# Storing the high and low halves in natural layout, and projecting q and k with 64-row matmuls that alternate between the batches

## The chip, the cores and the metric

The kernel runs on one core of one Trainium2 chip. The metric is device microseconds of one execution, the median over several runs. Before the change that median is 579.02 us.

A core has a matrix engine (TensorE, called PE in the profile), a vector engine (DVE), a scalar engine (ACT), a general engine (GpSimd, POOL) and a queue engine (SyncE, SP) that issues transfers. Each runs its own list of instructions in order and waits on semaphores that the others raise.

## The reference: what is computed

There are 32 batches of 64 channels by 512 positions. A layer norm over the positions gives Q; the context gives K and V. One attention and one sparse feed-forward follow, each added back behind a tanh gate:

```python
q = jnp.einsum('oc,bcn->bon', Wq, Q) + bq[None, :, None]
k = jnp.einsum('oc,bcn->bon', Wk, K) + bk[None, :, None]
v = jnp.einsum('oc,bcn->bon', Wv, V) + bv[None, :, None]
energy = jnp.einsum('bcn,bcm->bnm', q, k)
attention = jax.nn.softmax(energy, axis=-1)
out = jnp.einsum('bcm,bnm->bcn', v, attention)
...
inter = xf @ c1_w.T @ c2_w.T
idx = jnp.argmax(blk, axis=-1) + jnp.arange(0, INTER, SPARSITY)
h = jax.nn.relu(jnp.einsum('bkm,bm->bk', w1_g, xf))
out = jnp.einsum('bk,bkm->bm', h, w2_g)
```

Wq and Wk are 32 by 64, Wv is 64 by 64. The argmax must not flip, so nearly every operand is carried as a rounded high half plus a low half that holds the rest.

## The kernel before, in words

Two batches form a **pair** (128 partitions: 64 channels of batch 0, then 64 of batch 1); there are 16 pairs. Two pairs form a **tile** of 256 tokens for the feed-forward; there are 8 tiles.

For each pair: `ctx_high` (ACT, L616) rounds the context to `cs`, `ctx_low` (POOL, L537) subtracts to get its low half; `xn` (ACT), `xn_high` (ACT, L629) and `xn_low` (POOL, L545) do the same for the normalised x in `xs`. Here `xs` and `cs` have two slots, one for each batch. In slot b the high half stands in the 64 partitions in which batch b lives, and the low half in the other 64. So both ACT and POOL do their step as two 64-partition instructions. One 128-row matmul of slot b against a weight that is stacked twice (`wqh`) then sums high and low at once, and a second against `wql` (zero in the other 64 rows) adds the low half of the weight. `proj_q` (L985, L986) and `proj_k` (L994, L995) are four matmuls each, `proj_v` (L1005, L1006) four more. The q and k results of the two batches lie in the two halves of a two-bank PSUM tile (`ring0` or `ring1`, used in turn by `bank`); `q_high`, `k_high` (ACT) and `q_low`, `k_low` (DVE, L797, L804) copy them out. `energy(p, i)` (L1018, i = 0 to 3) makes the scores, `energy_max` (DVE, L830), `energy_exp` (ACT, L662), `p_high` (ACT, L673) and `p_low` (DVE, L840) the weights `ph`, which SP transposes to `pt`. `weigh_high` (L1035) and `weigh_low` (L1045) multiply v with them in pieces of 64 output columns, batch 0 and batch 1 in turn. `rank` (L1057 to L1059), `mask` (L1070, four times, all in the one PSUM tile `psM`) and `pick` (DVE, L892 and L899) find the argmax; SP transposes its result (`turn_mask`). For each tile `up` (L1085 to L1090) and `down` (L1104 to L1106) are the two layers of the feed-forward, 28 steps of each.

The order of the work on each engine is set by tables. `plan()` takes for every step a beat from the table of its pair or tile, adds the pair's or tile's start (`PAIR_AT`, `TILE_AT`), and sorts; `walk()` on each engine issues that engine's steps in that order. Beats are sort keys only: what a step really waits for are its semaphores.

A program prints the functions that the change touches here:

Of the kernel before, what the change touches and what calls it, by code (L numbers as in the profile page):

```python
# [44 lines left out]
PAIR_FIRST = [(-142.73, "ctx_high"), (-140.47, "ctx_low"), (-131.96, "power"), (-126.36, "xn"),  # L45
              (-120.67, "proj_k"), (-117.54, "stats"), (-113.25, "stats_sum"), (-109.65, "k_high"),
              (-100.36, "xn_high"), (-80.19, "load"), (-78.5, "xn_low"), (-72.06, "z_ctx"), (-60.29, "proj_q"),
              (-52.77, "q_high"), (-51.18, "k_low"), (-37.43, "q_low"), (-11.28, "energy", 0), (-11.11, "proj_v"),
              (-5.72, "energy_max", 0), (-3.65, "energy_exp", 0), (1.61, "v_scale"), (4.56, "z_add"),
              (10.96, "v_high"), (16.39, "v_low"), (16.68, "p_high", 0), (17.43, "turn_high", 0),  # L50
              (22.71, "p_low", 0), (26.68, "energy", 1), (29.56, "turn_low", 0), (30.7, "energy_max", 1),
              (31.06, "energy", 2), (32.46, "energy_max", 2), (32.58, "energy_exp", 1), (36.25, "energy", 3),
              (36.66, "turn_v"), (37.06, "p_high", 1), (39.87, "energy_exp", 2), (40.79, "energy_max", 3),
              (41.99, "p_low", 1), (42.13, "p_high", 2), (42.58, "turn_low", 1), (44.87, "p_low", 2),
              (44.91, "energy_exp", 3), (46.84, "turn_high", 1), (48.68, "recip"), (48.95, "turn_high", 2),
              (52.46, "recip_out"), (52.57, "turn_low", 2), (52.62, "p_high", 3), (55.7, "turn_high", 3),
              (56.8, "p_low", 3), (57.87, "turn_low", 3), (58.24, "weigh_high"), (59.31, "recip_in"),
              (59.58, "res_power"), (59.79, "weigh_low"), (62.27, "normed"), (62.61, "residual"),
              (63.17, "res_stats"), (64.81, "res_sum"), (69.78, "y"), (70.01, "y_high"), (72.92, "y_low"),
              (74.88, "turn_x2"), (79.85, "rank"), (81.37, "rank_split"), (83.23, "mask", 0), (83.36, "pick", 0),  # L60
              (85.19, "mask", 1), (87.82, "pick", 1), (95.83, "mask", 2), (97.87, "pick", 2), (99.61, "mask", 3),
              (102.39, "pick", 3), (118.71, "turn_mask")]

PAIR_SECOND = [(-71.87, "z_ctx"), (-71.82, "stats"), (-28.94, "ctx_high"), (-25.21, "stats_sum"),
               (-24.7, "ctx_low"), (-23.03, "power"), (-15.15, "xn"), (-6.07, "xn_high"), (-3.1, "xn_low"),
               (-1.68, "proj_q"), (-1.16, "proj_k"), (-1.11, "q_high"), (-0.37, "q_low"), (0.96, "k_high"),
               (3.89, "proj_v"), (8, "k_low"), (8.52, "z_add"), (10.11, "v_scale"), (11.16, "energy", 0),
               (13.05, "v_high"), (13.43, "energy_max", 0), (14.59, "v_low"), (15.01, "energy_exp", 0),
               (16.7, "energy", 1), (16.74, "p_high", 0), (17.71, "turn_high", 0), (18.17, "energy_max", 1),
               (19.22, "turn_v"), (20.79, "energy_exp", 1), (21.95, "p_high", 1), (22.45, "p_low", 0),  # L70
               (22.48, "turn_low", 0), (23.42, "energy", 2), (23.81, "energy", 3), (25.3, "energy_max", 2),
               (25.57, "energy_max", 3), (25.62, "p_low", 1), (26.18, "turn_high", 1), (26.42, "energy_exp", 2),
               (29.16, "load"), (30.24, "p_high", 2), (30.73, "energy_exp", 3), (30.82, "p_low", 2),
               (32.2, "recip"), (32.69, "p_high", 3), (32.85, "turn_low", 1), (34, "turn_high", 2),
               (35.01, "p_low", 3), (35.38, "recip_out"), (36.34, "turn_high", 3), (37.91, "turn_low", 2),
               (38.98, "recip_in"), (39.15, "turn_low", 3), (40.6, "weigh_high"), (43.82, "weigh_low"),
               (44.78, "normed"), (45.01, "residual"), (47.69, "res_stats"), (49.61, "res_sum"),
               (49.66, "res_power"), (52.11, "y_high"), (54.18, "y"), (54.53, "y_low"), (55.32, "turn_x2"),
               (59.89, "rank"), (60.23, "rank_split"), (61.41, "mask", 0), (62.31, "pick", 0), (64.07, "mask", 1),
               (66.62, "pick", 1), (68.06, "mask", 2), (69.39, "pick", 2), (70.97, "mask", 3), (72.06, "pick", 3),  # L80
               (73.28, "turn_mask")]
# [1078 lines left out]
```

## Time and profile before

| | us |
|---|---|
| median of three runs | 579.02 |
| the three runs | 576.74, 579.44, 579.02 |
| the profiled execution, its own time | 576.5 |
| its span in the trace | 574.7 |
| TensorE busy | 477.7 (83%) |
| DVE busy | 469.6 (82%) |
| ACT busy | 340.3 (59%) |
| POOL busy | 198.1 (34%) |

Busy times are sums of instruction durations over the span. A matmul's duration in the trace is longer than the spacing of matmuls that follow one another, since they are pipelined; the price of a matmul in a full stretch is the difference of two starts.

### The profile page before, as it was taken

Reading aid. Unit: us, or ns where it says so; the run is one execution under the profiler, and the core shown is the slowest. Engines: PE = TensorE matmul, PEld = TensorE weight load, DVE = VectorE, ACT = ScalarE, POOL = GpSimd, SP = SyncE. Lnnn points to the kernel's source line nnn. Section 1 sums busy time; section 2 is a strip of 40 time slices with the busy share of each in tenths; the row PEclk is TensorE's granted clock in tenths of the full one; section 3 lists DMA queues with packets and bytes.
Section 4 is the critical chain, followed back from the end, with each engine's and each line's share of the span. In section 5 each row is a group of like instructions: output and inputs, shape, how many; then the busy total and the mean of one; then the engine's idle time right before and its main releaser. Section 6 shows DMA issues by size and latency. Waiting matters only on the chain.

```text
span 574.7 us, 9242 instructions
## 1 busy us (share of the span) xinstructions
PE 477.7 (83%) x3092; PEld 305.7 (53%) x3092; DVE 469.6 (82%) x712; ACT 340.3 (59%) x584; POOL 198.1 (34%) x181
## 2 busy tenths in 40 slices
PE   1220442647999999999999999999999999999997
PEld 0110221324864586558655864586558645864863
DVE  3999889888999999899989899999898989864211
ACT  3554567494949494949494949494949393720110
POOL 4221318785616160616061506150615070010000
PEclk9999985758999999999999999999999999999999
DMA  7499998978677686758575867685769474841101
GB/s 253 112 203 200 248 226 202 185 142 157 125 139 128 146 156 120 137 135 140 136 141 132 141 133 140 134 147 127 145 129 170 105 141 96 137 101 45 29 0 38
DMA packets 220096, 79.34 MB, mean 138 GB/s; under 512 B 205584, under 2 KB 206224, under 8 KB 220048
## 3 DMA queue, kind: packets, MB, share of 16 engines
q1 hardware_dynamic: 220048, 78.75, 67.1%
q8 instruction: 25, 0.41, 0.3%
q14 instruction: 23, 0.19, 0.1%
HBM read 25.17 MB, written 4.26 MB: 51 GB/s over the span
## 4 chain that ended last, share of the span: by engine, by line
PE 66%; DMA 3%; DVE 3%; issue 1%; SPq 1%; POOL 0%; DVEq 0%; POOLq 0%
PE psF L1088 8%; PE psF L1090 7%; PE psF L1089 7%; PE psF L1104 7%; PE psF L1106 7%; PE psF L1105 7%; PE psA L1035 4%; PE ring L1018 3%; DMA x<-yh 3%; PE psM L1070 2%; PE psA L1045 2%; PE psF L1085 2%; DVE ph L840 1%; PE ring L985 1%; PE ring L1005 1%
## 5 line engine op out<-in xcount | busy, mean ns | idle before, releaser
L1088 PE MATMUL psF<-x,w1s 128*128 128x256 f16 x448 | 122.4, 273 | 0.0
L1090 PE MATMUL psF<-x,w1s 128*128 128x256 f16 x448 | 122.1, 273 | 0.0
L1089 PE MATMUL psF<-x,w1s 128*128 128x256 f16 x448 | 122.1, 273 | 0.0
L662 ACT ACTIVATE pe<-ring,nmax 128x512 f32<-128x512 f32 x128 | 86.4, 680 | 24.2 <-DVE nmax L830 22.9
L840 DVE SCALAR_TENSOR_TENSOR ph<-pe,ph 128x1024 f16<-128x1024 f32 x64 | 87.3, 1363 | 1.6 <-ACT ph L673 1.3
L1104 PE MATMUL psF<-w2h,hh 128*128 128x512 f16 x224 | 85.4, 381 | 0.0
L1105 PE MATMUL psF<-w2h,hl 128*128 128x512 f16 x224 | 84.9, 379 | 0.0
L1106 PE MATMUL psF<-w2l,hh 128*128 128x512 f16 x224 | 84.9, 379 | 0.0
L1018 PE MATMUL ring<-ks,qs 128*128 128x512 f32 x128 | 48.0, 474 | 43.4 <-ACT pe L662 23.9
L830 DVE TENSOR_REDUCE nmax<-ring 128x2 f32<-128x1024 f32 x64 | 77.8, 1217 | 7.7 <-PE ring L1018 7.5
L561 POOL TENSOR_TENSOR rrstd<-rrstd,half 128x1 f32<-128x1 f32 x16 | 9.2, 577 | 187.2 <-DVE rrstd L872 187.2
L673 ACT ACTIVATE ph<-pe 128x1024 f16<-128x1024 f32 x64 | 67.6, 1056 | 5.4 <-DMA pt<-ph 3.8
L702 ACT ACTIVATE hh<-psF 128x512 f16<-128x512 f32 x56 | 32.9, 588 | 47.4 <-PE psF L1090 47.3
L545 POOL TENSOR_TENSOR xs<-xn,xs 64x512 fp32r<-64x512 f32 x32 | 43.1, 1346 | 49.7 <-ACT xs L629 48.4
L949 DVE SCALAR_TENSOR_TENSOR hl<-psF,hh 128x512 f16<-128x512 f32 x56 | 38.3, 683 | 21.6 <-ACT hh L702 21.2
L537 POOL TENSOR_TENSOR cs<-ct,cs 64x512 fp32r<-64x512 f32 x32 | 45.4, 1420 | 29.3 <-ACT cs L616 27.7
L1018 PEld LDWEIGHTS ring<-ks,qs 128*128 128x128 f32 x128 | 23.1, 205 | 55.0 <-ACT pe L662 25.3
L1088 PEld LDWEIGHTS psF<-x,w1s 128*128 128x128 f16 x448 | 43.8, 98 | 13.5 <-issue 6.5
L892 DVE TENSOR_REDUCE bmax<-psM 128x16 f32<-128x512 f32 x64 | 39.8, 622 | 10.8 <-PE psM L1070 10.3
L899 DVE TENSOR_TENSOR eq<-psM,bmax 128x496 fp8e4<-128x496 f32 x64 | 39.2, 613 | 9.7 <-DVE bmax L892 2.4
L1089 PEld LDWEIGHTS psF<-x,w1s 128*128 128x128 f16 x448 | 43.9, 98 | 5.6
L1090 PEld LDWEIGHTS psF<-x,w1s 128*128 128x128 f16 x448 | 43.8, 98 | 5.1
(113 smaller groups left out, 910.8 us busy)
## 6 DMA issues: line engine op xcount, KB each, us to landing
stage<-in_w SPq DMA_DIRECT2D x42, 256.0 KB, 3.3
ct<-in_ctx SPq DMA_DIRECT2D x16, 256.0 KB, 3.7
xt<-in_x SPq DMA_DIRECT2D x16, 256.0 KB, 3.7
rows<-spare SPq DMA_DIRECT2D x32, 128.0 KB, 3.0
out<-res SPq DMA_DIRECT2D x16, 256.0 KB, 3.1
pt<-ph SPq DMA_TRANSPOSE x128, 3.3
hl<-in_c SPq DMA_DIRECT2D x1, 896.0 KB, 5.0
hh<-in_c SPq DMA_DIRECT2D x1, 256.0 KB, 5.5
```

What stands on the lines that cost most here:

```text
L537: eng.tensor_tensor(cs[lo, b, :], ct[hi, j, :], cs[hi, b, :].bitcast(F32), ALU.subtract).then_inc(s_clo, 1)
L662: act(pe[:, n % ESLOTS, k, :], bank(7 * p + 3 + i)[:, k, :], ACT.Exp, bias=nmax[:, n % 4, k:k + 1], accum_out=ssum[:, p % 4, col:col + 1]) ...
L673: act(ph[:, n % HSLOTS, 0, :, :], pe[:, n % ESLOTS, :, :], ACT.Copy, scale=PSC).then_inc(s_phi, 1)
L830: eng.tensor_reduce(nmax[:, n % 4, :], bank(7 * p + 3 + i)[:, :, :], AX_X, ALU.max, negate=True).then_inc(s_emax, 1)
L840: eng.scalar_tensor_tensor(out=ph[:, n % HSLOTS, 1, :, :], in0=pe[:, n % ESLOTS, :, :], scalar=PSC, in1=ph[:, n % HSLOTS, 0, :, :], op0=AL ...
L1018: last = mm(bank(r)[:, k, :], qs[:, p % 2, b, n:n + P], ks[:, p % 2, b, :], start=True, stop=True)
L1088: mm(o, w1s[:, 0, c, cols], xh, start=False, stop=False)
L1089: mm(o, w1s[:, 1, c, cols], xh, start=False, stop=False)
L1090: last = mm(o, w1s[:, 0, c, cols], xl, start=False, stop=(c == NC - 1))
L1104: mm(o, hh[:, u, cols], w2h[:, u, :], start=(u == 0), stop=False)
L1105: mm(o, hl[:, u, cols], w2h[:, u, :], start=False, stop=False)
L1106: last = mm(o, hh[:, u, cols], w2l[:, u, :], start=False, stop=(u == NU - 1))
```

## The change

The halves get their natural layout: slot 0 of `xs` and `cs` is the high half of both batches, slot 1 the low half, each batch in its own 64 partitions. ACT and POOL make each in one 128-partition instruction. `project` then computes q (and k) as three products for each batch, high by high, low by high, high by low, each a matmul of 64 rows; batch 0 uses the rows 0 to 63 of the array, batch 1 the rows 64 to 127, in turn, with results in different PSUM banks. That makes six matmuls where four were. `proj_v` becomes three 128-row matmuls with a weight that is block-diagonal over the two batches. The low weights lose their zero halves, and with them go three DVE memsets and some small DVE instructions of the setup. All order tables (`PAIR_*`, `TILE_*`, `WEIGHT_ITEMS`, `PAIR_AT`, `TILE_AT`) are new.

```diff
-PAIR_ITEMS = [(-23.18, "load"), (-20.18, "ctx_high"), (-18.47, "ctx_low"), (-17.4, "stats"), (-13.44, "stats_sum"),
+PAIR_ITEMS = [(-47.07, "load"), (-29.09, "ctx_high"), (-17.59, "ctx_low"), (-13.74, "stats"), (-13.53, "power"),
...
-        wqh, wql = sb("wqh", [P, P], F32R), sb("wql", [P, 2, P], F32R)
-        wkh, wkl = sb("wkh", [P, P], F32R), sb("wkl", [P, 2, P], F32R)
-        wvh, wvl = sb("wvh", [P, 2, P], F32R), sb("wvl", [P, 2, P], F32R)
+        wqh, wql = sb("wqh", [P, P], F32R), sb("wql", [P, P], F32R)
+        wkh, wkl = sb("wkh", [P, P], F32R), sb("wkl", [P, P], F32R)
+        wvh, wvl = sb("wvh", [P, P], F32R), sb("wvl", [P, P], F32R)
...
             def xn_low(p):
                 wait(eng, s_qps, p)
-                for b in range(2):
-                    hi, lo = halves(b)
-                    eng.wait_ge(s_xhi, 2 * p + b + 1)
-                    eng.tensor_tensor(xs[lo, b, :], xn[hi, :], xs[hi, b, :].bitcast(F32), ALU.subtract).then_inc(s_xlo, 1)
-                    eng.wait_ge(s_xlo, 2 * p + b + 1)
+                eng.wait_ge(s_xhi, p + 1)
+                eng.tensor_tensor(xs[:, 1, :], xn[:, :], xs[:, 0, :].bitcast(F32), ALU.subtract).then_inc(s_xlo, 1)
+                eng.wait_ge(s_xlo, p + 1)
...
             def xn_high(p):
                 eng.wait_ge(s_xn, p + 1)
                 wait(eng, s_qps, p)
-                for b in range(2):
-                    hi, _ = halves(b)
-                    act(xs[hi, b, :], xn[hi, :], ACT.Copy).then_inc(s_xhi, 1)
+                act(xs[:, 0, :], xn[:, :], ACT.Copy).then_inc(s_xhi, 1)
...
+            def project(o, wh, wl, v):
+                for k, (w, half_of) in enumerate(((wh, 0), (wh, 1), (wl, 0))):
+                    for b in range(2):
+                        part = slice(b * C, (b + 1) * C)
+                        last = mm(o[:, b, :], w[part, :], v[part, half_of, :], start=(k == 0), stop=(k == 2))
+                return last
+
             def proj_q(p):
-                eng.wait_ge(s_xlo, 2 * p + 2)
+                eng.wait_ge(s_xlo, p + 1)
                 ring_free(eng, 7 * p)
-                o = bank(7 * p)
-                for b in range(2):
-                    mm(o[:, b, :], wqh[:, :], xs[:, b, :], start=True, stop=False)
-                    last = mm(o[:, b, :], wql[:, b, :], xs[:, b, :], start=False, stop=True)
-                last.then_inc(s_qps, 1)
+                project(bank(7 * p), wqh, wql, xs).then_inc(s_qps, 1)
...
                 o = bank(7 * p + 2)[:, 0, :]
-                for b in range(2):
-                    mm(o, wvh[:, b, :], cs[:, b, :], start=(b == 0), stop=False)
-                    last = mm(o, wvl[:, b, :], cs[:, b, :], start=False, stop=(b == 1))
-                last.then_inc(s_vps, 1)
+                mm(o, wvh[:, :], cs[:, 0, :], start=True, stop=False)
+                mm(o, wvh[:, :], cs[:, 1, :], start=False, stop=False)
+                mm(o, wvl[:, :], cs[:, 0, :], start=False, stop=True).then_inc(s_vps, 1)
```

`ctx_high`, `ctx_low` and `proj_k` change as `xn_high`, `xn_low` and `proj_q` do. Of the tables one line of `PAIR_ITEMS` stands above for all.

The tables move instructions on every engine. First TensorE in the middle of the program. Before, the projection of q (`xs`), a mask (`psM`) and the projection of k (`cs`):

```order
L985 MATMUL ring<-xs,wqh 128x512
L986 MATMUL ring<-xs,wql 128x512
L985 MATMUL ring<-xs,wqh 128x512
L986 MATMUL ring<-xs,wql 128x512
L1070 MATMUL psM<-c2s,ts 128x512
L994 MATMUL ring<-cs,wkh 128x512
L995 MATMUL ring<-cs,wkl 128x512
L994 MATMUL ring<-cs,wkh 128x512
L995 MATMUL ring<-cs,wkl 128x512
```

The same place in the changed kernel (`L961` is the matmul in `project`, `L1045` the mask, `L1060` to `L1065` are `up`); the shape printed is that of the output:

```order
L1065 MATMUL psF<-x,w1s 128x256
L961 MATMUL ring<-xs,wqh 128x512 x4
L961 MATMUL ring<-xs,wql 128x512 x2
L1045 MATMUL psM<-c2s,ts 128x512
L961 MATMUL ring<-cs,wkh 128x512 x4
L961 MATMUL ring<-cs,wkl 128x512 x2
L1060 MATMUL psF<-eqt,tieb 128x256
```

The mask still stands between the two projections, so that each group of 64-row matmuls has 128-row matmuls on both sides of it.

TensorE near the start, behind the ranking of pair 0 (`c1h`, `c1l`), before:

```order
L1059 MATMUL psM<-x,c1h 128x128
L1070 MATMUL psM<-c2s,ts 128x512
L985 MATMUL ring<-xs,wqh 128x512
L986 MATMUL ring<-xs,wql 128x512
L985 MATMUL ring<-xs,wqh 128x512
L986 MATMUL ring<-xs,wql 128x512
L1070 MATMUL psM<-c2s,ts 128x512
```

And in the changed kernel:

```order
L1034 MATMUL psM<-x,c1h 128x128
L961 MATMUL ring<-xs,wqh 128x512 x4
L961 MATMUL ring<-xs,wql 128x512 x2
L1045 MATMUL psM<-c2s,ts 128x512
L961 MATMUL ring<-cs,wkh 128x512 x4
L961 MATMUL ring<-cs,wkl 128x512 x2
L1045 MATMUL psM<-c2s,ts 128x512
```

The first mask of pair 0 now stands behind the q projection of pair 2.

ACT in the first 70 us, around the scores of pair 0 (`pe` is the exponential, `w` a cast of the feed-forward weights, `xn` the norm), before:

```order
L622 ACTIVATE xn<-xt,rstd 128x512
L662 ACTIVATE pe,ssum<-ring,nmax 128x512 x2
L692 ACTIVATE w<-stage,rscale 128x512 x2
L673 ACTIVATE ph<-pe 128x1024
L662 ACTIVATE pe,ssum<-ring,nmax 128x512 x2
L629 ACTIVATE xs<-xn 64x512 x2
L673 ACTIVATE ph<-pe 128x1024
L662 ACTIVATE pe,ssum<-ring,nmax 128x512 x2
L642 ACTIVATE qs<-ring,bqc 128x1024
```

And in the changed kernel:

```order
L648 ACTIVATE pe,ssum<-ring,nmax 128x512 x2
L678 ACTIVATE w<-stage,rscale 128x512
L659 ACTIVATE ph<-pe 128x1024
L610 ACTIVATE xn<-xt,rstd 128x512
L615 ACTIVATE xs<-xn 128x512
L633 ACTIVATE ks<-ring,bkc 128x1024
L628 ACTIVATE qs<-ring,bqc 128x1024
```

The norm of pair 1 and its high half moved from between the exponentials of pair 0 to behind the last of them.

## Rows read from the trace of the kernel before

**Rows 1.** The page, part 1: busy time, share of the span, instructions

```profile
PE 477.7 (83%) x3092; PEld 305.7 (53%) x3092; DVE 469.6 (82%) x712; ACT 340.3 (59%) x584; POOL 198.1 (34%) x181
```

**Rows 2.** Busy time by stretches: from:to, length, busy (instructions) by engine, clock, DMA

```profile
0.00:141.00 141.00, 50.66 (x182) 29.01 (x182) 118.53 (x191) 81.12 (x132) 65.17 (x55) 0.84 0.84 192
141.00:217.00 76.00, 74.57 (x539) 51.51 (x540) 70.45 (x105) 56.47 (x102) 32.06 (x30) 1.00 0.75 140
217.00:274.00 57.00, 56.96 (x387) 36.59 (x385) 51.87 (x77) 39.80 (x69) 21.27 (x21) 1.00 0.69 136
530.00:574.70 44.70, 40.88 (x279) 27.01 (x277) 7.09 (x10) 4.18 (x7) 0.00 (x0) 1.00 0.09 24
```

**Rows 3.** What TensorE waited for from 141 us on: total us, times, longest

```profile
PE psF L1085 <- issue: 1.5, 2, 1.1
PE psM L1057 <- DMA x<-yh: 1.4, 4, 0.5
```

**Rows 4.** Timeline of TensorE's matmuls: start us, duration us, what, count

```profile
191.36 0.40 PE L994 MATMUL ring<-cs,wkh 128*128 128x512 f32 x1
191.59 0.40 PE L995 MATMUL ring<-cs,wkl 128*128 128x512 f32 x1
191.92 1.92 PE L1035 MATMUL psA<-pt,vt 128*64 128x512 f16 x16
193.76 0.38 PE L1070 MATMUL psM<-c2s,ts 128*128 128x256 f32 x1
193.99 0.40 PE L1005 MATMUL ring<-cs,wvh 128*128 128x512 f32 x1
...
198.10 0.38 PE L1105 MATMUL psF<-w2h,hl 128*128 128x512 f16 x1
198.31 0.38 PE L1106 MATMUL psF<-w2l,hh 128*128 128x512 f16 x1
```

**Rows 5.** Timeline of TensorE's weight loads, same columns

```profile
161.39 0.10 PEld L1090 LDWEIGHTS psF<-x,w1s 128*128 128x128 f16 x1
161.50 0.19 PEld L985 LDWEIGHTS ring<-xs,wqh 128*128 128x128 f32 x1
161.61 0.19 PEld L986 LDWEIGHTS ring<-xs,wql 128*128 128x128 f32 x1
```

**Rows 6.** DVE before 141 us by line (busy, mean ns), and durations of the whole run (min/median/max)

```profile
L840 DVE SCALAR_TENSOR_TENSOR ph<-pe,ph 128x1024 f16<-128x1024 f32 x12 | 17.5, 1457 | 0.4 <-ACT ph L673 0.2
L730 DVE TENSOR_SCALAR rscale<-rexp 128x2 int32<-128x2 int32 (+1 forms) x8 | 3.3, 413 | 0.3
L840 DVE SCALAR_TENSOR_TENSOR ph<-pe,ph x64: 1207/1224/2293, 41.9 to 503.5; 128x1024 f16<-128x1024 f32 x64
L730 DVE TENSOR_SCALAR rscale<-rexp x8: 153/170/1192, 16.6 to 54.0; 128x2 int32<-128x2 int32 x7, 128x1 int32<-128x1 int32 x1
```

**Rows 7.** POOL before 141 us by line: busy us, mean ns, idle before

```profile
L545 POOL TENSOR_TENSOR xs<-xn,xs 64x512 fp32r<-64x512 f32 x8 | 12.6, 1579 | 20.3 <-ACT xs L629 19.9
L537 POOL TENSOR_TENSOR cs<-ct,cs 64x512 fp32r<-64x512 f32 x8 | 11.8, 1478 | 25.0 <-ACT cs L616 24.6
L552 POOL TENSOR_TENSOR res<-res,xt 128x512 f32<-128x512 f32 x4 | 5.1, 1274 | 2.4 <-issue 1.7 <-POOL xs L545 0.6
```

**Rows 8.** Timeline of all engines where TensorE's first `up` starts

```profile
137.50 0.42 DVE L899 TENSOR_TENSOR eq<-psM,bmax 128x248 fp8e4<-128x248 f32 x1
...
138.11 1.29 SPq L498 DMA_TRANSPOSE eqt<-eq  x1
...
141.75 0.27 PE L1085 MATMUL psF<-eqt,tieb 128*128 128x256 fp8e4 x1 [1.10 <-issue]
```

**Rows 9.** Timeline of ACT, and of TensorE, at pair 1's q projection

```profile
59.13 1.27 ACT L629 ACTIVATE xs<-xn 64x512 fp32r<-64x512 f32 x2
...
63.04 0.68 ACT L662 ACTIVATE pe<-ring,nmax 128x512 f32<-128x512 f32 x1
...
63.44 0.80 PE L985 MATMUL ring<-xs,wqh 128*128 128x512 f32 x1 [7.90 <-POOL xs L545]
```

More of the change, by code:

```diff
@@ L42 @@
 RES = 6
[L45 to L81, printed above, removed]
@@ new lines @@
+PAIR_LAST = [(-50.2, "load"), (-39.91, "stats"), (-22.14, "ctx_high"), (-17.76, "ctx_low"), (-15.8, "stats_sum"),
+             (-10.36, "power"), (-10.04, "xn"), (-7.1, "xn_high"), (-5.25, "xn_low"), (-3.25, "proj_q"),
+             (-1.39, "z_ctx"), (-0, "q_high"), (0.08, "proj_k"), (1.09, "q_low"), (1.88, "proj_v"),
+             (4.1, "v_scale"), (4.32, "k_high"), (5.82, "k_low"), (5.97, "v_high"), (8.26, "v_low"),
+             (8.45, "energy", 0), (9.3, "turn_v"), (9.32, "z_add"), (11.13, "energy_max", 0), (11.99, "energy", 1),
+             (12.13, "energy_exp", 0), (12.16, "p_high", 0), (12.21, "energy_max", 1), (13.06, "energy_exp", 1),
+             (13.29, "energy", 2), (14.57, "p_low", 0), (14.81, "turn_high", 0), (17.41, "turn_low", 0),
+             (17.51, "energy_max", 2), (17.66, "energy_exp", 2), (17.78, "p_high", 1), (18.45, "p_high", 2),
+             (18.76, "energy", 3), (20.4, "energy_max", 3), (21.47, "p_low", 1), (21.55, "turn_high", 1),
+             (21.87, "turn_high", 2), (22.87, "energy_exp", 3), (23.5, "p_high", 3), (24.01, "recip"),
+             (24.66, "turn_low", 1), (25.16, "turn_high", 3), (25.54, "p_low", 2), (27.1, "recip_out"),
+             (27.53, "turn_low", 2), (28.17, "p_low", 3), (28.52, "weigh_high"), (33.99, "turn_low", 3),
+             (35.4, "weigh_low"), (35.7, "res_power"), (37.69, "recip_in"), (38, "normed"), (39.81, "residual"),
+             (42.6, "y"), (44.26, "y_high"), (48.92, "res_stats"), (49.16, "y_low"), (50.44, "turn_x2"),
+             (50.47, "res_sum"), (51.77, "rank"), (52.72, "rank_split"), (53.97, "mask", 0), (57.18, "pick", 0),
+             (57.51, "mask", 1), (58.94, "pick", 1), (61.15, "mask", 2), (66.47, "pick", 2), (67.59, "mask", 3),
+             (73.33, "pick", 3), (80.31, "turn_mask")]
@@ L989, in proj_k @@
             def proj_k(p):
-                eng.wait_ge(s_clo, 2 * p + 2)
+                eng.wait_ge(s_clo, p + 1)
                 ring_free(eng, 7 * p + 1)
-                o = bank(7 * p + 1)
-                for b in range(2):
-                    mm(o[:, b, :], wkh[:, :], cs[:, b, :], start=True, stop=False)
-                    last = mm(o[:, b, :], wkl[:, b, :], cs[:, b, :], start=False, stop=True)
-                last.then_inc(s_kps, 1)
+                project(bank(7 * p + 1), wkh, wkl, cs).then_inc(s_kps, 1)
```

237 lines of the change are left out of this document (117 added, 120 removed), and 94 rows, old and new, of tables (TILE_FIRST, TILE_ITEMS, TILE_LAST, WEIGHT_ITEMS).

## The prediction

> **What bounds the kernel now.** I read the busy times first. TensorE and DVE are both busy for over 80% of the span [rows 1], so the page alone does not say which of them sets the end. The table by stretches does. Before 141 us DVE is busy for 118.5 of 141 us and TensorE for 50.7. From 217 to 274 us, which is about one tile (57 us), TensorE is busy without a gap and DVE for 51.9 of 57; the last 45 us are TensorE's feed-forward of the last tile with DVE nearly idle [rows 2]. The waits agree: from 141 us to the end the two longest waits of TensorE come to 1.5 and 1.4 us in total [rows 3]. So there are two parts. TensorE's first `up` starts at 141.75 us [rows 8], and until then DVE's list is the bound. After it come 574.7 - 141.75 = 433 us that are TensorE's own work, in which every us added to or taken from TensorE is a us of the result. ACT and POOL have room in both.
>
> The moment that joins them is the last `pick` of pair 1: DVE finishes it at 137.92, SP issues the transpose at 138.11, and the first `up` starts 3.6 us later [rows 8].
>
> **TensorE's part, the price of a matmul.** Starts of 512-column f32 matmuls in a full stretch are 0.23 us apart (191.36 and 191.59), of f16 ones 0.21 to 0.22 (198.10 and 198.31) [rows 4]. The 0.40 and 0.38 that stand as durations are not the price.
>
> **What the weighting tells of packed matmuls.** Row L1035 is 16 matmuls of 64 columns, the two batches in turn. From the start of the matmul ahead of it (191.59) to the start of the second matmul behind it (193.99) are 2.40 us [rows 4]. One f32 matmul (0.23), eight f16 slots (8 x 0.215 = 1.72) and a mask of half width (0.12) make 2.07. So the 16 take eight slots, they run two by two, and 0.33 us are left over. I read this as the price of going over to half-array matmuls and back: a weight load that otherwise lies under the matmul ahead of it is exposed on both sides. A load takes 0.10 us in f16 and 0.19 in f32 [rows 5], and 0.10 going in (f16 v) plus 0.19 coming out (f32 mask) is 0.29 of the 0.33.
>
> The Trainium skill, "TensorEngine Tiling (Array Packing)", section Tiling Modes, says that changing the tiling mode drains TensorE. The 0.33 us [rows 4] agree; that rows of half the array cost the same as columns no run here shows. With the rule the sum is the one below, without it the first rival.
>
> **Projections.** q and k are each four matmuls now, 4 x 0.23 = 0.92 us. They become six of 64 rows. If the two batches run together as in the weighting, that is three slots, 0.69. To that comes the change-over. For q the load going in is f32 (0.19 instead of 0.10) and the mask behind it is f32 as before: 0.33 + 0.09 = 0.42. For k the load going in is f32, the `up` or `down` behind it f16: 0.33 + 0.09 - 0.09 = 0.33. The new order keeps a mask between q and k, so neither price is shared. q: 0.69 + 0.42 - 0.92 = +0.19. k: 0.69 + 0.33 - 0.92 = +0.10. v goes from four whole matmuls to three with no change of shape: -0.23. Together **+0.06 us for a pair**. The projections of pairs 0 to 3 stand ahead of the first `up`, where TensorE has room, so 12 pairs count: **+0.7 us**. The bounds are wide, since no row shows a 64-row matmul: free change-over gives -0.69 for a pair, -8.3 us; no packing at all gives the upper rival below.
>
> In the weighting the new order puts a score matmul between `weigh_high` and `weigh_low` where v or a mask stood. It was two groups before and is two now: nothing.
>
> **ACT and POOL.** ACT makes a high half in one instruction instead of two (1.27 us for two [rows 9]); at the same free size one of 128 partitions should take half of that. POOL's two of 1.48 and 1.58 us mean become one, and its 128-partition sum of the same free size takes 1.27 [rows 7]. After 141 us POOL is busy for 21.3 of 57 us and ACT for 39.8 [rows 2], so their saving is covered by TensorE's 57 and is worth nothing there. Were that cover gone, DVE's 51.9 would be next.
>
> Before 141 us POOL matters through DVE. `p_low` on DVE has a median of 1.224 us and a mean of 1.457 there; `rscale` 0.170 and 0.413 [rows 6]. I take the stretched ones as those that met POOL at the memory. That is 12 x 0.233 + 8 x 0.243 = 4.7 us. POOL's halves are 24.4 of its 65.2 busy us [rows 7, 2] and become 8 x 1.27 = 10.2, which is 22% of its work gone: 0.22 x 4.7 = **-1.0 us**. Between 0 (POOL only meets DVE elsewhere) and -4.7. The memsets and small loads dropped from the setup lie in the first microseconds, where DVE waits for transfers: nothing.
>
> **The new order before the first `up`.** I compared the DVE list up to the last `pick` of pair 1: it holds the same 106 steps in both kernels. So the order cannot shorten DVE's work there, only its waits. DVE is idle for 141 - 118.5 = 22.5 us [rows 2], a good part in the first 13 us on transfers. I take 0, with -3 to +5 as bounds.
>
> **Sum.** 576.5 (own time of the profiled execution, 1.8 over its span) + 0.7 - 1.0 = 576.2. The median of the runs is 2.5 above the profiled execution, and I keep that: **578.7 us**. That is 0.3 below 579.02, no change.
>
> **Rivals.**
>
> *The change-over is free for rows.* Half the rows and all the rows might need no drain, since the loads of the two batches go to different rows. For it: loads of whole f32 weights already start 0.11 us apart though each takes 0.19 [rows 5], so loads overlap well. Against it: every packed group in the trace pays. Then -0.69 x 12 - 1.0 = -9.3: **569.7 us**.
>
> *The two batches do not run together* (slower). The packing in the trace is of columns, with f16 data; here it is of rows, f32, with the sums of both batches arriving at PSUM at once. If six matmuls take six slots, a projection is 1.38: q +0.88, k +0.79, v -0.23, so +1.44 for a pair, +17 us: **595 us**. A milder form is that only the loads take turns, 2 x 0.19 = 0.38 for each of three products: q +0.64, k +0.55, v -0.23, +0.96 for a pair, +11.5: **589.5 us**. It decides as soon as two loads take more than the 0.23 of a slot. Against it stand the 0.11 us between loads [rows 5] and the eight slots of the weighting [rows 4].
>
> The Trainium skill, "TensorE: Matmul & The Clock Gate", Part 3, says that a weight load overlaps a matmul in flight only where the row groups differ. By that rule each product would expose its 0.19, a projection be 3 x 0.42 = 1.26, and the pair +1.2 dearer: 592.4 us. The trace disagrees, since whole-array loads lie under whole-array matmuls in it [rows 5]; I give it 3 of the 17 in 100 below.
>
> *The first `up` comes later* (slower). ACT now makes the norm and the high half of pair 1 behind the last exponential of pair 0. In the trace it starts the high half at 59.13, and the last exponential at 63.04, which ends at 63.72; the q projection follows the half by 4.3 us [rows 9]. If DVE gets to `q_low` of pair 1 as early as now, it waits for up to 63.72 - 59.13 = 4.6 us, and DVE is the bound there: **583.3 us**. For it: DVE has no other work in its list while it waits, and behind it the first mask of pair 0 now also stands behind a projection. Against it: the exponentials of pair 0 wait for DVE steps that the new order brings forward. It decides if these come less than 4.6 us earlier.
>
> **How the numbers follow.** The forecast has 41 in 100, free change-over 18, no running together 17, a later first `up` 24. What a measurement can tell from no change is about 0.5%, 2.9 us. The forecast's own part with its unknown of the order (-3 to +5) falls faster for 10, same 27, slower 4. The first rival is faster (18), the second slower (17), the third slower for 19 and same for 5. So faster 0.28, same 0.32, slower 0.40. The likeliest single case is no change, and that is the predicted time; its own range is 575 to 583. The range of 8 in 10 takes in the free change-over and the milder form of the second rival, and leaves out the full form: 570 to 590.
>
> **What would show it.** In the profile after, the six matmuls of a projection start in three pairs with 0.23 us between pairs, and 0.3 to 0.4 us are left over around each group: the forecast. Pairs without anything left over: first rival. Starts all 0.23 apart, or pairs 0.38 apart: second. The first `up` later than 144 us with DVE waiting for ACT or TensorE between 60 and 110 us: third. A tile should take 57.1 to 57.3 us; 55.8 is the first rival, 59 or more the second. Wrong altogether I would be if TensorE had gaps after the first `up`: that would mean that the new order makes TensorE wait for masks or scores, for which the trace before gives no price.

## The result and the profile after

| | before | after |
|---|---|---|
| median | 577.4 us (20 runs) | 580.76 us (20 runs) |
| lowest to highest | 576.14 to 579.75 | 576.73 to 583.5 |
| profiled execution, its own time | 576.5 | 579.1 |
| its span | 574.7 | 577.0 |
| first `up` starts | 141.75 | 140.61 |
| from there to the start of the last matmul | 429.15 | 432.57 |

The ratio is 1.005, with a 95% interval of 1.0034 to 1.0067. The changed kernel is slower by half a per cent. The forecast was 578.7 us and no change, worked out from the 579.02 us of three runs; over 20 runs the kernel before takes 577.4. Measured from there the forecast is 577.1 us and the result 3.7 above it. The time lies in the range of 570 to 590, on the other side of the old one.

The page, part 1 (busy time, share of the span, instructions), is the answer to [rows 1]:

```profile
PE 480.1 (83%) x3140; PEld 293.5 (51%) x3140; DVE 458.6 (79%) x706; ACT 319.1 (55%) x552; POOL 163.5 (28%) x149
```

Every engine but TensorE has less to do: DVE 11 us, ACT 21, POOL 35. So the code did lighten them, and the time still went up. The busy times by stretches, as in [rows 2]:

```profile
0.00:141.00 141.00, 53.10 (x198) 26.72 (x199) 113.46 (x186) 76.89 (x126) 56.59 (x47) 0.83 0.80 195
141.00:217.00 76.00, 73.30 (x525) 47.15 (x524) 69.07 (x103) 52.66 (x95) 24.23 (x24) 1.00 0.74 141
217.00:274.00 57.00, 56.79 (x394) 35.16 (x392) 51.03 (x78) 36.93 (x66) 17.59 (x17) 1.00 0.68 134
```

From 141 to 217 us TensorE was busy for 74.57 of 76 us and is for 73.30 now. It waits where it did not. What TensorE waited for from 141 us on (total us, times, longest), against the two lines of [rows 3]:

```profile
PE psM L1032 <- DMA x<-yh: 3.0, 6, 1.3
PE psM L1045 <- DVE eq L876: 1.2, 2, 0.9
PE ring L961 <- POOL xs L535: 0.4, 1, 0.4
PE ring L993 <- DVE vw L800: 0.3, 1, 0.3
PE psF L1060 <- issue: 0.3, 1, 0.3
```

The first line is `rank`, which waits for the transposed row `x`. With the smaller ones the marked waits behind the first `up` are 5.14 us in 11 places; before they were 2.15 in 7 (3.25 with the 1.10 ahead of the first `up`; the expectation of the first run below has 1.1 and 2.2 for these). A mark begins only at the modelled end of the matmul ahead, and that is 0.38 us behind its start where the next could have started after 0.22 [rows 4]. So each mark is about 0.16 short (an estimate from these two numbers), and as the shortest mark in the runs here is 0.15, a wait under about 0.3 shows none. By this the waits cost 6.9 us after and 3.3 before. That is 3.6 us more, where the stretch grew by 3.4: TensorE's own work has not grown.

Timeline of TensorE around a q and a k projection (start us, duration us, what, count), for [rows 4]:

```profile
187.60 0.73 PE L961 MATMUL ring<-xs,wqh 64*128 64x512 f32 x4 [0.38 <-POOL xs L535]
188.17 0.40 PE L961 MATMUL ring<-xs,wql 64*128 64x512 f32 x2
188.50 0.39 PE L1079 MATMUL psF<-w2h,hh 128*128 128x512 f16 x1
188.72 0.38 PE L1080 MATMUL psF<-w2h,hl 128*128 128x512 f16 x1
...
189.48 0.74 PE L961 MATMUL ring<-cs,wkh 64*128 64x512 f32 x4
190.05 0.40 PE L961 MATMUL ring<-cs,wkl 64*128 64x512 f32 x2
190.38 0.39 PE L1079 MATMUL psF<-w2h,hh 128*128 128x512 f16 x1
```

The two `wkl` matmuls together last 0.40, as one alone does, so they start together. The group takes 190.38 - 189.48 = 0.90 us: three slots of 0.23 and 0.21 left over. The rows do run two by two. Some more is lost ahead of a group. From the last matmul of a `down` to the first of a projection are 0.31 us in this kernel, and from one matmul of a `down` to the next 0.22 (188.50 and 188.72).

### The profile page after: what moved, and what is told of

It reads as the page before. It is cut to its first block, busy times and chain, and to the rows that moved or that the text cites. A ratio compares the mean times of both kernels' runs of the same rounds, so it can differ in the third digit from the quotient of the medians.

```text
span 577.0 us, 9236 instructions
## 1 busy us (share of the span) xinstructions
PE 480.1 (83%) x3140; PEld 293.5 (51%) x3140; DVE 458.6 (79%) x706; ACT 319.1 (55%) x552; POOL 163.5 (28%) x149
## 4 chain that ended last, share of the span: by engine, by line
PE 36%; DVE 6%; DMA 4%; issue 3%; POOL 1%; ACT 0%; DVEq 0%; POOLq 0%; SPq 0%; ACTq 0%
PE psF L1063 4%; PE psF L1064 4%; PE psF L1065 4%; PE psF L1079 4%; PE psF L1081 4%; PE psF L1080 4%; DMA x<-yh 3%; PE psA L1010 2%; PE ring L961 2%; PE psM L1045 1%; PE ring L993 1%; PE psF L1060 1%; DVE nmax L807 1%; PE psA L1020 1%; DMA pt<-ph 1%
## 5 line engine op out<-in xcount | busy, mean ns | idle before, releaser
L1065 PE MATMUL psF<-x,w1s 128*128 128x256 f16 x448 | 122.1, 273 | 0.0
L817 DVE SCALAR_TENSOR_TENSOR ph<-pe,ph 128x1024 f16<-128x1024 f32 x64 | 81.0, 1266 | 3.9 <-DMA pt<-ph 3.5
L993 PE MATMUL ring<-ks,qs 128*128 128x512 f32 x128 | 51.1, 484 | 36.6 <-DVE vw L800 19.3
L551 POOL TENSOR_TENSOR rrstd<-rrstd,half 128x1 f32<-128x1 f32 x16 | 13.6, 853 | 204.2 <-DVE rrstd L849 204.2
L1065 PEld LDWEIGHTS psF<-x,w1s 128*128 128x128 f16 x448 | 43.8, 98 | 5.1
L535 POOL TENSOR_TENSOR xs<-xn,xs 128x512 fp32r<-128x512 f32 x16 | 29.5, 1842 | 52.2 <-ACT xs L615 52.2
L1045 PE MATMUL psM<-c2s,ts 128*128 128x512 f32 x64 | 32.9, 514 | 7.2 <-DVE eq L876 6.3
```

Of the source, the lines that this page charges most:

```text
L817: eng.scalar_tensor_tensor(out=ph[:, n % HSLOTS, 1, :, :], in0=pe[:, n % ESLOTS, :, :], scalar=PSC, in1=ph[:, n % HSLOTS, 0, :, :], op0=AL ...
L993: last = mm(bank(r)[:, k, :], qs[:, p % 2, b, n:n + P], ks[:, p % 2, b, :], start=True, stop=True)
L1065: last = mm(o, w1s[:, 0, c, cols], xl, start=False, stop=(c == NC - 1))
```

## The experiments

"Before" ran beside each of them with a median of 576.2 to 577.2 us. "Part" is the time from the start of the first `up` to the start of the last matmul, read from TensorE's timeline.

### The code and the order apart

The change is two edits, so each was run without the other. The kernel before with the new tables:

> The kernel before with the order tables of the changed one, nothing else. Theory A (the order): the loss lies in waits of TensorE that the new order makes after the first feed-forward step; the two traces show visible waits of 5.1 us there against 1.1 us in the kernel before (2.2 with the one ahead of the first step). Then this kernel is slower than the kernel before by 2 to 4 us, 1.004 to 1.007. Theory B (the code): the 64-row groups with their change-over cost the time, +0.25 us or more for a pair. Then this kernel takes the time of the kernel before, within 1 us.

607.44 us, ratio 1.0524 (1.0489 to 1.0558). The order alone costs 30 us, where the expectation had 2 to 4. What TensorE waited for from 141 us on:

```profile
PE psM L1055 <- DMA x<-yh: 15.9, 13, 1.9
PE ring L1003 <- DVE qs L795: 4.2, 6, 1.0
```

The changed kernel with the old tables:

> The changed kernel with the order tables of the kernel before. Theory A: the code alone costs almost nothing (12 pairs at +0.03 to +0.06 us for TensorE, less POOL work before the first feed-forward step), so 0.997 to 1.002 of the kernel before. Theory B: the code alone costs 2 to 4 us, 1.004 to 1.007.

574.63 us, ratio 0.9945 (0.9922 to 0.9967). So the code alone gains 0.5%, which neither theory had, and the order takes 1% from it. Code -2.6, order +30, both +3.4: the effects do not add. The new order is bearable only with the new code.

Of e2 the profiled execution was the fastest of its runs (571.4), with its first `up` at 137.18. To see whether that start belongs to the tables, both were profiled again.

> A second look at the changed kernel with the order tables of before. Its first profiled execution took 571.4 us, the fastest of its runs (median 574.6), with the first up at 137.2 us and 428.3 us from there to the last matmul. If the old tables make the start 3 us shorter, the first up stands at 136 to 138 again; if that was one lucky start, it stands at 139.5 to 142 and the 428.3 stay within 1 us.

> A second look at the changed kernel itself. First profile: first up at 140.6 us, 432.6 from there to the last matmul, the runs with the same tables (580 us) 140.3 and 142.8, 433.6 and 434.1. If the new order's cost lies behind the first up, the part is again 432 to 434.5 us against 428 of the old tables; if it was chance, it comes out near 429.

| changed code with | own time | first `up` | part | marked waits |
|---|---|---|---|---|
| old tables (e2) | 571.4 | 137.18 | 428.25 | 2.64 (8) |
| old tables (e13) | 574.75 | 140.47 | 428.53 | 2.95 (8) |
| new tables (after) | 579.1 | 140.61 | 432.57 | 5.14 (11) |
| new tables (e14) | 578.24 | 140.66 | 431.75 | 4.92 (11) |

The early start was one of e2's execution: the second one has 140.47, against 140.66. The part differs in both: 428.4 against 432.2 us (means of two), 3.8 us that the order loses behind the first `up`. The waits (with 0.16 for each) are 4.1 against 6.8, which is 2.7 of it, and of the growth of the marks themselves (2.8 to 5.0) the waits before `rank` are 1.8. The medians, 574.63 and 580.76, lie further apart, by 6.1 us. Both profiled executions of the changed kernel are faster than its median, by 1.7 and 2.5 us, so the two profiles may show too little of the loss; where the other 2.3 us lie is open.

### Does the packing hold, and what does it cost?

The rows 0 to 63 and 64 to 127 are issued in turn. Issued one batch after the other:

```diff
-                for k, (w, half_of) in enumerate(((wh, 0), (wh, 1), (wl, 0))):
-                    for b in range(2):
+                for b in range(2):
+                    for k, (w, half_of) in enumerate(((wh, 0), (wh, 1), (wl, 0))):
```

> The changed kernel, but project() issues the three products of batch 0 and then the three of batch 1, so that matmuls of the same 64 rows stand next to one another. If two matmuls run together only when neighbours use different rows, a projection takes six slots of 0.23 us less what the one meeting of the two batches saves, 0.4 to 0.7 us more; 24 projections after the first feed-forward step give +10 to +17 us over the changed kernel, 1.02 to 1.035 of the kernel before. If the alternation is worth nothing, the time is that of the changed kernel.

580.24 us, ratio 1.0048 (1.0026 to 1.0069): the time of the changed kernel. The alternation, which gives the change its name, does nothing here. TensorE's timeline of this kernel says why:

```profile
191.78 0.73 PE L961 MATMUL ring<-cs,wkh 64*128 64x512 f32 x4
192.35 0.40 PE L961 MATMUL ring<-cs,wkl 64*128 64x512 f32 x2
192.68 0.39 PE L1079 MATMUL psF<-w2h,hh 128*128 128x512 f16 x1
```

In the program a `wkl` stands third and one sixth. In the trace both start at 192.35: the two together last 0.40, as one alone does. The group takes 0.90 us as before.

To price the change-over, q and k were made of three whole matmuls. The kernel leaves out that each batch has its own 64 rows: the two batches are summed into one another, so q and k hold other values.

```diff
-                for k, (w, half_of) in enumerate(((wh, 0), (wh, 1), (wl, 0))):
-                    for b in range(2):
-                        part = slice(b * C, (b + 1) * C)
-                        last = mm(o[:, b, :], w[part, :], v[part, half_of, :], start=(k == 0), stop=(k == 2))
+                for k, (w, half_of, b) in enumerate(((wh, 0, 0), (wh, 1, 1), (wl, 0, 0))):
+                    last = mm(o[:, b, :], w[:, :], v[:, half_of, :], start=(k < 2), stop=(k > 0))
```

> The changed kernel, but q and k are made by three 128-row matmuls instead of six of 64 rows; this mixes the two batches, so q and k are not the right values and the time alone is read. It keeps the three slots and takes the change-over away. If the change-over costs 0.29 us for a projection as the starts in the trace suggest, 24 of them are 7 us: 5 to 7 us below the changed kernel, 0.993 to 0.996 of the kernel before. If the change-over is free, the time is that of the changed kernel, 1.005.

571.34 us, ratio 0.9902 (0.9872 to 0.9932). Part 427.16, marked waits 6.10 (16). Without waits that is 427.16 - 6.10 - 16 x 0.16 = 418.5, against 432.57 - 6.9 = 425.7 of the changed kernel: 7.2 us for 24 groups, **0.30 us for a group**. That is the 0.21 left over in a group and the 0.09 lost ahead of it (0.31 less 0.22). The median fell by more than expected, 9.4 us: in the profiled execution the first `up` stands at 138.21 besides, 2.4 us earlier than in that of the changed kernel, and whether the whole rows did that is open.

### Why the new order costs TensorE time: the place of rank

Between `weigh_low` of a pair and its `rank` runs a chain through four engines. Here is that of pair 13, which has the longest wait in the changed kernel (timeline of all engines, same columns):

```profile
455.36 1.05 PE L1020 MATMUL psA<-pt,vt 128*64 128x512 f16 x8
...
456.61 1.07 DVE L828 TENSOR_TENSOR att<-psA,rows 128x512 f32<-128x512 f32 x1
...
458.20 0.74 DVE L835 SCALAR_TENSOR_TENSOR res<-att,vsc,res 128x512 f32<-128x512 f32 x1
...
460.74 0.55 POOL L551 TENSOR_TENSOR rrstd<-rrstd,half 128x1 f32<-128x1 f32 x1 [14.09 <-DVE rrstd L849]
...
462.35 1.27 POOL L529 TENSOR_TENSOR cs<-ct,cs 128x512 fp32r<-128x512 f32 x1
...
463.95 1.16 POOL L559 TENSOR_TENSOR yh<-y,yh 128x512 f16<-128x512 f32 x1 [0.33 <-ACT y L665]
...
465.17 1.23 SPq L485 DMA_TRANSPOSE x<-yh  x1
...
469.89 0.23 PE L1032 MATMUL psM<-x,c1h 128*128 128x128 f16 x1 [1.33 <-DMA x<-yh]
```

A part of this wait is not the order's. The transpose landed 4.7 us after it was issued, the longest of the 16, where the median is 3.2:

```profile
DMA to landing us min/median/max: 3.0/3.2/4.7
```

With the old tables pair 13 waits too, 1.07 us in e13 with a landing of 4.3.

The reader should look at the distance from the start of `weigh_low` to the start of `rank`. I took it for pairs 2 to 12 of each kernel; the pairs whose `weigh_low` the trace splits or lacks are left out.

| kernel | us from `weigh_low` to `rank`, pairs 2 to 12 | marked waits before `rank` |
|---|---|---|
| before | 15.5 to 16.8 | 0 to 0.5 |
| changed code, old tables (e13) | 15.3 to 16.6 | 0 to 0.3 |
| changed kernel | 13.3 to 13.7 | 0 to 0.6 |
| old code, new tables (e1) | 14.4 to 15.0 | 0.8 to 1.65 |

The old order put 15.3 us or more between the two. The new one leaves 13.3, and with that 4 of the 11 pairs wait a little: the chain takes about as long, and no slack is left. That needs a second look, since in the kernel before 3 of the 11 wait as well. The time from the issue of the transpose to `rank` settles it. In the changed kernel it is 3.2 to 3.6 us in all these pairs, and the transposes land after 3.0 to 3.5. In e13 it is 4.0 to 5.1 in every second pair (4, 6, 8, 10, 12), where the landings of four of the five take 3.3 to 3.8; the others are nearly as tight. What the room is worth shows at pair 8. In e13 that transpose took 5.1 us to land, and in e3, which has the new tables, 4.7. `rank` in e13, then in e3:

```profile
322.96 0.23 PE L1034 MATMUL psM<-x,c1h 128*128 128x128 f16 x1 [0.22 <-DMA x<-yh]
```

```profile
327.87 0.23 PE L1032 MATMUL psM<-x,c1h 128*128 128x128 f16 x1 [1.39 <-DMA x<-yh]
```

The shorter landing brings the longer wait. With the old code the chain is longer, and each of these pairs waits. POOL in e1 shows what is longer:

```profile
454.11 1.29 POOL L561 TENSOR_SCALAR rrstd<-rmv,rrstd 128x1 f32<-128x1 f32 x1
455.49 2.63 POOL L535 TENSOR_TENSOR cs<-ct,cs 64x512 fp32r<-64x512 f32 x2
458.20 1.16 POOL L567 TENSOR_TENSOR yh<-y,yh 128x512 f16<-128x512 f32 x1
```

`ctx_low` stands between `res_power` and `y_low` in POOL's list. As two halves it takes 2.63 us, as one piece 1.27. The first test was to set it behind `y_low`, in both kernels (of the tables `PAIR_ITEMS` is shown; `PAIR_LAST` changes alike):

```diff
-PAIR_ITEMS = [(-47.07, "load"), (-29.09, "ctx_high"), (-17.59, "ctx_low"), (-13.74, "stats"), (-13.53, "power"),
+PAIR_ITEMS = [(-47.07, "load"), (-29.09, "ctx_high"), (-15.0, "ctx_low"), (-13.74, "stats"), (-13.53, "power"),
```

> The kernel before with the new order tables, and ctx_low set behind y_low instead of ahead of it on POOL (PAIR_ITEMS and PAIR_LAST); nothing else changes place except power at one spot. With the new tables as they are it took 607.4 us, and rank waited 15.9 us in 13 waits for the transposed row. Theory: in that kernel POOL's ctx_low is two halves of 2.63 us together, stands on the chain residual, res_stats, res_power, y_low, turn_x2, rank, and holds y_low up by 1.3 us after ACT has written y; TensorE has too little work behind weigh_low to hide that. Then the swap gives back about 13 x 1.3 = 17 us less a remainder of waits: 590 to 595 us. If y_low isn't what rank waits for (the transpose behind the others on the queue, or DVE's part), 603 to 609.

608.69 us, ratio 1.0558 (1.0525 to 1.0591): the time did not move, where 590 to 595 were expected. The wait did. What TensorE waited for from 141 us on in this kernel:

```profile
PE ring L983 <- POOL xs L543: 14.7, 12, 4.0
PE psM L1055 <- DMA x<-yh: 2.3, 5, 0.6
```

The wait before `rank` fell from 15.9 us to 2.3, and its distance to 13.3 to 13.8 us, nearly that of the changed kernel. In its place TensorE waits 14.7 us for POOL's low half of `xs`, which is two halves as well in this code. I read this as an order that is tight for POOL at two places one behind the other, both of which the old code misses. That is argued: the swap itself sets `ctx_low` behind `y_low` and so nearer to `xn_low`, and no run took the halves of `xs` apart from those of `cs`.

> The changed kernel (580.8 us) with the same swap of ctx_low and y_low. Here ctx_low is one piece of 1.27 us and is over at 463.62 where y is written at about 463.8, so by the same theory it holds nothing up: 579.5 to 581, no change. If POOL's place matters in the changed kernel too, 577 to 579.

580.13 us, ratio 1.0058 (1.0038 to 1.0078): no change to the changed kernel, as expected. Its `ctx_low` ends as `y` is written.

The second test was to set `rank` later. First by 3.0 beats, together with `rank_split`, `mask`, `pick` and `turn_mask`:

```diff
-              (45.51, "y_low"), (49.44, "turn_x2"), (51.05, "rank"), (52.1, "rank_split"), (53.32, "mask", 0),
+              (45.51, "y_low"), (49.44, "turn_x2"), (54.05, "rank"), (55.1, "rank_split"), (56.32, "mask", 0),
```

> The kernel before with the new order tables, in which rank and what hangs on it (rank_split, mask, pick, turn_mask) stand 3.0 beats later in PAIR_ITEMS and PAIR_LAST. That kernel with the new tables as they are took 607.4 us, and TensorE stood idle 21.5 us in it after the first up, most of it before rank on the transposed row x<-yh (15.9 us, 13 times). If the place of rank behind weigh_low is the cause, that wait goes nearly whole: 590 to 595 us, gaps of 4 to 8 us. If something else in the tables is the cause (the first tables, the place of the halves), the idle time moves to other matmuls and the time stays within 603 to 610.

> The changed kernel with the same shift of rank, rank_split, mask, pick and turn_mask by 3.0 beats in PAIR_ITEMS and PAIR_LAST. It took 580.8 us, with 5.1 us of gaps after the first up, 2.3 of them on x<-yh before rank. If rank's place is what the new order costs, 577 to 579 us and no wait on x<-yh. If it is not, 580 to 582, and later mask and pick may bring waits of their own on the psM ring.

656.29 us (1.1417, 1.1366 to 1.1468) and 639.97 us (1.1119, 1.1073 to 1.1165). Both expectations were far off. What TensorE waited for in the second of them:

```profile
PE ring L980 <- DVE qs L774: 29.1, 12, 3.0
PE psF L1060 <- DVE res L933: 6.6, 5, 1.8
...
PE psM L1032 <- DMA x<-yh: 0.5, 1, 0.5
```

The wait before `rank` is gone (0.5). But the picks now stand ahead of a later pair's `q_low` in DVE's list, and `v` waits for it through the ring. My shift moved five steps on three engines and so tested too much at once. With `rank` alone, 2.3 beats later on TensorE:

```diff
-              (45.51, "y_low"), (49.44, "turn_x2"), (51.05, "rank"), (52.1, "rank_split"), (53.32, "mask", 0),
+              (45.51, "y_low"), (49.44, "turn_x2"), (52.1, "rank_split"), (53.31, "rank"), (53.32, "mask", 0),
```

> The changed kernel with rank alone set to just ahead of mask 0 of its pair (2.3 beats later), on TensorE only, past one or two other steps; the steps of DVE stay where they are. Theory that rank's place is the cost: its waits for x<-yh (2.3 us as marked) go, some comes back as DVE waiting for rank and TensorE for ts: 578 to 580 us. If the cost lies elsewhere in the new order: 580 to 582. The earlier shift by 3 beats of all five steps moved DVE's picks past q_low, and energy waited 29 us for qs; here that can't happen.

592.88 us, ratio 1.0278 (1.0245 to 1.031), far from the 578 to 580 expected. TensorE's waits:

```profile
PE psM L1045 <- DVE ts L858: 11.7, 14, 0.8
PE ring L980 <- DVE qs L774: 2.2, 5, 0.6
...
PE psM L1032 <- DMA x<-yh: 0.3, 1, 0.3
```

Again the wait before `rank` goes (0.3), and again a dearer one comes: the first mask now stands right behind `rank` and waits for DVE's `rank_split`. So `rank`'s place is squeezed from both sides. That TensorE's waits before `rank` come from its early place is shown. That moving it by itself would give the loss back is refuted at both shifts tried, 2.3 and 3.0 beats: only the old tables as a whole did.

### Fewer change-overs

Each packed group costs 0.30 us, so groups beside one another should be cheaper. Behind the first `up` the changed kernel has 50 packed steps in 50 groups. With the old tables the same code has 44 groups, mostly since k stands right ahead of `weigh_high` in 5 of 12 pairs. All four kernels here are the changed code with the old tables (574.6 us, 44 groups) and only the beats named moved. First k behind q:

```diff
-              (-1.73, "z_ctx"), (-1.08, "z_add"), (0.55, "q_high"), (0.71, "proj_k"), (2.19, "k_high"),
+              (-1.809, "proj_k"), (-1.73, "z_ctx"), (-1.08, "z_add"), (0.55, "q_high"), (2.19, "k_high"),
```

> The changed kernel with the order tables of before (574.6 us), and proj_k moved right behind proj_q in PAIR_SECOND, PAIR_ITEMS and PAIR_LAST. The packed rows of k then follow the packed rows of q, and one change-over between the 64-row tiles and the whole array goes for each of 12 pairs. By the 0.27 us per group that whole rows gave back: 12 x 0.27 = 3.2 us less, 571 to 572 us. If a change-over costs nothing by itself, 574 to 575; if k there comes too early for its mask or holds a PSUM buffer that others want, 575 to 578.

> The kernel of the run before in this call, with weigh_low besides right behind weigh_high in PAIR_ITEMS and PAIR_LAST, so that the two packed groups of the weighting are one. By 0.27 us for each of 14 pairs another 3.8 us less: 567 to 568 us. Against it: weigh_low right behind weigh_high needs both halves of the energies earlier, and a wait of TensorE on ScalarE's exponential of 0.3 us or more a pair eats the whole gain: then 571 to 574.

Then `weigh_low` (33.9 to 32.301) behind `weigh_high` and q (-1.81 to 0.709) ahead of k; and of that the first alone:

> The changed kernel with the order tables of before (574.6 us), proj_q moved to right ahead of proj_k in PAIR_ITEMS (q_high with it), and weigh_low right behind weigh_high in PAIR_ITEMS and PAIR_LAST. In the trace with the old tables k stands often right ahead of weigh_high, so moving k to q gave nothing; moving q to k should leave k's place and save q's own change-over, 0.2 to 0.3 us for 12 pairs, and the merged weighting 0.1 for 12: 2.4 to 4.8 us less, 570 to 572. If the later q makes q_low and the scores late, 573 to 577.

> The changed kernel with the tables of before, and weigh_low right behind weigh_high in PAIR_ITEMS and PAIR_LAST, nothing else moved. A group of 24 in one piece left over 0.57 us where two groups left over 0.68, so TensorE has 0.1 us less for 14 pairs, 1.5 us; k stays next to the weighting. It passes a mask and v, so k's mask and v come 1 us later: if nobody waits for them, 572.5 to 573.5 us; if the gain is taken back by waits as in the two merges before, 574 to 577.

| | groups | median (ratio, interval) | part | marked waits | work |
|---|---|---|---|---|---|
| old tables (e13) | 44 | 574.6 of e2 (0.9945, 0.9922 to 0.9967) | 428.53 | 2.95 (8) | 424.3 |
| k beside q (e7) | 37 | 576.78 (1.0005, 0.9985 to 1.0025) | 431.52 | 6.65 (17) | 422.2 |
| and one weighting (e8) | 25 | 572.61 (0.9943, 0.9925 to 0.9962) | 428.77 | 4.44 (13) | 422.2 |
| q beside k, one weighting (e12) | 21 | 577.18 (0.9999, 0.998 to 1.0019) | 431.25 | 7.31 (25) | 419.9 |
| one weighting (e15) | 32 | 575.66 (0.9974, 0.9949 to 0.9998) | 430.25 | 4.82 (15) | 423.0 |

"Work" is the part less the marked waits and 0.16 for each; waits without a mark are still in it. It falls by 1.3 to 4.4 us, in e12 by what was expected. The time falls nowhere by more than a measurement can tell: TensorE's waits (with 0.16 for each) grow by 2.3 to 7.1 us over those of e13. In e12 the longest sums are those for `eq` (2.5) and `x` (2.0); I take it that each step moved makes another late.

The group in pieces, in e7 and then in e8:

```profile
301.56 0.73 PE L961 MATMUL ring<-xs,wqh 64*128 64x512 f32 x4
302.14 0.39 PE L961 MATMUL ring<-xs,wql 64*128 64x512 f32 x2
302.37 0.63 PE L961 MATMUL ring<-cs,wkh 64*128 64x512 f32 x4
302.83 0.39 PE L961 MATMUL ring<-cs,wkl 64*128 64x512 f32 x2
303.15 0.49 PE L1045 MATMUL psM<-c2s,ts 128*128 128x512 f32 x1
```

```profile
303.74 1.92 PE L1010 MATMUL psA<-pt,vt 128*64 128x512 f16 x16
305.70 1.05 PE L1020 MATMUL psA<-pt,vt 128*64 128x512 f16 x8
306.69 0.38 PE L1045 MATMUL psM<-c2s,ts 128*128 128x256 f32 x1
```

q and k together take 303.15 - 301.56 = 1.59 us, which is six slots of 0.23 and 0.21: the 0.21 is paid once. The merged weighting takes 2.95 here where twelve slots are 12 x 0.215 = 2.58, so 0.37 are left over. But here `weigh_low` starts 305.70 - 303.74 = 1.96 us behind `weigh_high`, where eight slots are 1.72; I take the rest for a wait on its operands that is too short for a mark. In the middle of the program every second pair of e8 has none, and most pairs of e12 and e15. From e8:

```profile
277.14 1.92 PE L1010 MATMUL psA<-pt,vt 128*64 128x512 f16 x16
278.89 1.03 PE L1020 MATMUL psA<-pt,vt 128*64 128x512 f16 x8
279.85 0.39 PE L1045 MATMUL psM<-c2s,ts 128*128 128x256 f32 x1
```

There the group takes 2.71, and 0.13 are left over. Apart the two groups take 1.85 and 0.98 in e13, 0.25 over their slots, and each loses about 0.1 ahead of it. So merging weightings saves about 0.2 us a pair where both halves are ready, and the wait inside takes it back where they are not.

No kernel with the right values beats the changed code with the old tables: 0.9945, with e8 at 0.9943 its equal.

## Why the prediction was wrong, point by point

- **What bounds the kernel**: right. The first `up` splits it, and behind that each us of TensorE is a us of the result: its waits grew by 3.6 and the part by 3.4.
- **The batches run together**: right, three slots of 0.23. The second rival is out, with its milder form, and so is the Trainium skill's rule beside it ("TensorE: Matmul & The Clock Gate", Part 3), by which a projection would take 1.26 us: it takes 0.90, and in e3 loads lie under matmuls of the same rows (below).
- **The price of the change-over**: right in size. I put 0.42 and 0.33 for a group, e4 gives 0.30 for each. The Trainium skill's drain at a change of tiling mode ("TensorEngine Tiling (Array Packing)", Tiling Modes) fits the 0.30 for rows too, in that a change of shape costs time; whether the array drains no trace here shows. With 0.30 a pair changes by 2 x (0.69 + 0.30 - 0.92) - 0.23 = -0.09 us, where I had +0.06. The first rival, a free change-over, is out.
- **Less contention, -1.0 before the first `up`**: that start came 1.1 us earlier, as the sum has it, and `rscale`'s mean there fell from 413 to 168 ns. But `p_low`'s fell only from 1457 to 1431, so most of the 4.7 us that I had laid to POOL were not POOL's. POOL's whole piece was mis-sized: 1.27 forecast, 1.39 and 1.45 us mean before 141 us. One profile tells little of this term, since the same kernel with the old tables began its first `up` at 137.18 and at 140.47.
- **The third rival, a later first `up`**: its wait is there and is 0.33 us, not 4.6. ACT's high half of pair 1 starts at 55.82, earlier than the 59.13 of [rows 9], because the exponentials ahead of it moved forward too.
- **The step that failed** is in the part on the new order. I priced it before the first `up` only ("I take 0, with -3 to +5 as bounds") and behind it not at all: TensorE's list there got the same steps and so, I took it, the same time. Its waits cost 3.6 us more. It was the forecast's last sentence, "Wrong altogether I would be if TensorE had gaps after the first `up`", that came true, and I had given it no chance and no price.
- The same step holds the second mistake: that ACT's and POOL's saving behind the first `up` "is worth nothing there". Under the old order it is nearly so (-2.6 us in all). Under the new one it is worth far more, since the new order had spent it in advance. The new code takes 607.4 - 580.8 = 27 us less there. In the profiles 7.5 of them lie ahead of the first `up` (148.08 against 140.61) and 20.2 behind it (452.77 against 432.57), of which TensorE's own price of the change is 1 (12 x 0.09).

What could have been read from the profile before: the time from `weigh_low` to `rank` (15.5 us and more), the chain in it, and with the order of the changed kernel how much of TensorE's work was left between the two. For pair 8 the old order has 14 steps of `up`, 5 of `down` and 4 of `energy` between `weigh_low` and `rank`, the new one 10, 6 and 3. An `up` is 6 or 7 matmuls 0.11 us apart, about 0.71 us, a `down` three of 0.22, an `energy` two of 0.23: 4 x 0.71 + 0.46 - 0.65 = 2.7 us less. I looked at where steps stand, but did not add up what stands between two that depend on one another.

What stays open: of the 3.8 us that the order costs behind the first `up`, 2.7 are waits; that the 6 groups more are part of the rest was not tried by itself. How much of the first `up`'s time is the order's was not settled either: the new code with the new tables, whole or with beats moved, gave 140.30 to 143.46 (138.21 in e4), with the old ones 137.18 to 140.71.

## What to carry to other kernels

An order that is tuned to a kernel is tuned to the durations of its steps. When code and order change together, run the four combinations before anything else: here -2.6, +30 and +3.4 us told more than any row. For each chain that leaves a busy engine and comes back to it, write down its length and how much of that engine's work stands between; here an order with the same steps and 2 us less there was slower. And move one step on one engine in such a test, since a shift of a group moves what others wait for.

## What was not expected of the hardware

Matmuls on the two row halves do not need to be issued in turn to run together. In e3 the third and the sixth of the list started at the same moment, and the weight loads run ahead in the same way:

```profile
191.77 0.31 PEld L961 LDWEIGHTS ring<-cs,wkh 64*128 64x128 f32 x4 [0.35 <-issue]
192.12 0.19 PEld L961 LDWEIGHTS ring<-cs,wkl 64*128 64x128 f32 x2
```

Four loads fill 0.31 us where one takes 0.19, and the last two are a pair again. These two, at 192.12, lie under the `wkh` matmuls of the same rows, the last of which are in the trace until 192.51 (191.78 + 0.73). The 0.35 ahead of the first I read as the change-over; no run shows it apart from the rest.

POOL's low half of `xs` as one piece is not always the 1.27 us that I took from the sum [rows 7]. Its durations (min/median/max over the whole run), then those of its two halves in the kernel before and of the low half of `cs` as one piece:

```profile
L535 POOL TENSOR_TENSOR xs<-xn,xs x16: 1262/1906/2322, 11.7 to 470.1; 128x512 fp32r<-128x512 f32 x16
L545 POOL TENSOR_TENSOR xs<-xn,xs x32: 1257/1267/2155, 15.1 to 471.7; 64x512 fp32r<-64x512 f32 x32
L529 POOL TENSOR_TENSOR cs<-ct,cs x16: 1261/1273/1724, 7.8 to 462.4; 128x512 fp32r<-128x512 f32 x16
```

For `cs` the whole piece takes the time of one half, 1.27. For `xs` the shortest does as well, but the median is 1.91. Why, no run shows.
